# Sandwich block on one core: combine weights spread over partitions by DMA instead of by TensorE, and a third PSUM bank for each up projection

## The chip, the cores and the metric

One core of a Trainium2 chip runs the whole program. The metric is the device time of one execution in microseconds, as a median over executions. The engines are TensorE (PE; its weight loads are PEld), VectorE (DVE), ScalarE (ACT), GpSimd (POOL) and SyncE (SP), which here only issues DMAs.

## The reference, cut to what matters

```python
x = x + layernorm(attention(layernorm(x)))          # x: 8 batches x 512 tokens x 128, 16 heads of 8
# then, on xf = layernorm(x), 4096 tokens x 128:
scores  = softmax(xf @ gate_w.T); orig = scores; scores = scores + gate_b
keep the 2 best of 4 groups (by the sum of their 2 best), then the 2 best of 16 experts
combine = sum over the two of one_hot(idx, 16) * orig at idx      # 4096 x 16, two nonzeros a row
h1 = einsum('td,edi->tei', xf, We1) + be1                          # 16 experts, inner size 64
h3 = einsum('td,edi->tei', xf, We3) + be3
yo = einsum('tei,eid->ted', silu(h1) * h3, We2) + be2
y  = einsum('te,ted->td', combine, yo)
z  = (silu(xf @ ws1 + bs1) * (xf @ ws3 + bs3)) @ ws2 + bs2         # two shared experts as one of 128
x  = x + layernorm(y + z)
```

## The kernel before, in words

All 8 batches go through attention first (a loop over batches, with four groups of four heads in each), then all 8 go through the experts. The change works in the second part, which begins at about 447 us of the profiled span; only one constant is handled in the first.

In the expert part a batch of 512 tokens is one tile: activations lie transposed, channels on partitions and tokens along the free dimension. A batch is nine units, p = 0 to 8 (NP = 9). Unit 0 is the shared expert; each of units 1 to 8 is a pair of routed experts, 64 partitions each. `unit` on TensorE computes for unit p: the up projection h1 into a PSUM bank of `ps_a[0]`, the up projection h3 into one of `ps_a[1]` (each is `three_pass`, three 128x512 matmuls of split fp32 parts, lines 397 to 399), and for p >= 1 a seventh matmul (L615): it multiplies a constant 0/1 matrix `sel` with `cT`, the transposed combine weights, so that the weights of expert 2(p-1) stand on partitions 0 to 63 and those of the next expert on 64 to 127 of a bank `ps_c` (these are the banks `ps_b`). The h1, h3 and `ps_c` banks are double buffered. Then TensorE does `down` for unit p-2 into `ps_y` (three more matmuls), after waiting for `h_split`.

What happens to a unit on the others: ACT reads h1 and writes `silu` (L831, `silu_tile`); DVE computes (h3 + bias) * silu into `gated` (L1168) and `ps_c` * gated into `hbuf` (L1171), both in `hidden`; ACT rounds hbuf to `h_hi` (L838, `hidden_hi`, queued on ACT behind the silu of the next unit); POOL computes hbuf - h_hi into `h_lo` (L1371, `hidden_lower`); these two feed `down`. The order on each engine is written out by hand in a function `expert_batch`.

Between units, `expert_batch` also places: the combine weights of the next batch (DVE `combine`, L1058 and L1060, at p = 1; four TensorE transposes `c_transposes`, L648, after unit 2; ACT `evacuate_c`, L848, ahead of the silu of unit 3), the output of the batch before (ACT `evacuate_y` L842 at p = 2, TensorE `y_transposes` L641 after unit 3, a layernorm on DVE and POOL at p = 4 to 6, the residual sum `finish` L1208 at p = 7), and in batches 0 to 2 the rest of the attention of the last batch and the routing of the last two batches (L985 and others, in batch 2). SP loads `xfT_hi` and `xfT_lo` of coming batches from DRAM (L352, L353, 256 KB each) and stores the output (L357).

In the attention part SP moves slices of `qk_split` from one place in SBUF to another: `place_group` issues ten DMAs for each group of heads, of which four (L333) read 8 partitions twice each and four (L336) read 8 partitions once.

Of the kernel before, what the change touches and what calls it, by code (L numbers as in the profile page):

```python
# [38 lines left out]
P = 128  # L39
# [61 lines left out]
IDENT, MASK, SEL, TRI, REV = 0, P, 2 * P, 2 * P + (NP - 1) * P, 2 * P + (NP - 1) * P + EG * EG  # L101
# [20 lines left out]
def shape_constants():  # L122

    c = np.zeros((P, NCONST), np.float32)
    c[:, IDENT:IDENT + P] = np.eye(P)
    q, k = np.arange(P)[:, None], np.arange(P)[None, :]
    allowed = (k // CHUNK > q // CHUNK) | ((k // CHUNK == q // CHUNK) & (k <= q))
    c[:, MASK:MASK + P] = np.where(allowed, 0.0, MASKED)
    for p in range(NP - 1):
        for col in range(P):  # L130
            for half in range(2):
                c[half * E + 2 * p + col // INTER, SEL + p * P + col] = 1.0
    c[:, TRI:TRI + EG * EG] = (np.arange(EG)[None, :] < np.arange(EG)[:, None]).astype(np.float32).reshape(1, -1)
    c[:, REV:REV + E] = E - np.arange(E)
    for j in range(HG):
        c[ROWS + j, ONES + j] = c[ROWS + HG + j, ONES + j] = 1.0
    return c


def block_kernel(nc, x, w_attn, cols, w13, w2, b13, gate_w, rows, be2, const, out):  # L140
    ctx = ExitStack()
    with ctx:
        def sb(name, shape, dt=F32):
            return ctx.enter_context(nc.sbuf_tensor(name, shape, dt))
# [9 lines left out]
        sel = sb("sel", [P, (NP - 1) * P], F32R)  # L154
# [62 lines left out]
        cT = [kmf[:, 6 + i, :] for i in range(2)]  # L217
        comb = sb("comb", [P, NT, P])
# [12 lines left out]
        ps_h1 = [ps_a[0][:, 512 * i:512 * i + 512] for i in range(2)]  # L231
        ps_h3 = [ps_a[1][:, 512 * i:512 * i + 512] for i in range(2)]
        ps_c = ps_b
# [32 lines left out]
        xf_in = [sem("xf_in0"), sem("xf_in1")]  # L266
        wait_carrier = [sem("wait_carrier_dve"), sem("wait_carrier_pool")]
# [28 lines left out]
        def _(sp):  # L296
# [72 lines left out]
            load_xf(2, 0)  # L369
            save_xf(LAST, use_number(B, "xfT"))  # L370
            sp.wait_ge(xf_saved, 32 * B + 1)

            with sp.Fori(0, B // 2 - 2) as i:
                store_out(i * 2)
                load_xf(i * 2 + 3, 1)
                store_out(i * 2 + 1)
                load_xf(i * 2 + 4, 0)
            store_out(B - 4)
            load_xf(B - 1, 1)
            for b in range(B - 3, B):  # L380
                store_out(b)
# [4 lines left out]
        def _(pe):  # L386
# [210 lines left out]
            def unit(b, p, par, down_prev):  # L597
# [6 lines left out]
                early = isinstance(q, int) and q < 2  # L604
                if not early:
                    pe.wait_ge(silu_done, q - 1)
                three_pass(ps_h1[par], w13_hi[:, 0, p, :], w13_lo[:, 0, p, :], xs_hi, xs_lo
                           ).then_inc(h1_ready, 1)
                if not early:
                    pe.wait_ge(h_done, q - 1)  # L610
                last = three_pass(ps_h3[par], w13_hi[:, 1, p, :], w13_lo[:, 1, p, :], xs_hi, xs_lo)
                if p >= 1:
                    if p == 1:
                        pe.wait_ge(cT_ready, b + 1)
                    last = nc.tensor.matmul(ps_c[par][:, :], sel[:, P * (p - 1):P * p], cT[b_parity(b, par, p)],  # L615
                                            start=True, stop=True)
                last.then_inc(h3_ready, 1)
# [6 lines left out]
            def down(b, p, par):  # L624
# [4 lines left out]
                if p == 1:  # L629
                    c = cT[b_parity(b, par, p)]  # L630
                    nc.tensor.matmul(ps_y[:, :], be_hi[:, :], c, start=False, stop=False)
                    nc.tensor.matmul(ps_y[:, :], be_lo[:, :], c, start=False, stop=False)
# [11 lines left out]
            def c_transposes(b):  # L644

                pe.wait_ge(combine_ready, b + 1)
# [62 lines left out]
        def _(act):  # L709
# [49 lines left out]
            def split_experts(part):  # L759

                if part == 0:
# [4 lines left out]
                    nc.scalar.activation(sel[:, :], cst[:, SEL:TRI], ACT.Identity).then_inc(weights_hi, 1)  # L766
# [59 lines left out]
            def silu_tile(b, p, par):  # L826
# [4 lines left out]
                nc.scalar.activation(silu[p % 3], ps_h1[par], ACT.Silu, bias=b13c[:, 0, p:p + 1]).then_inc(silu_done, 1)  # L831
# [12 lines left out]
            def evacuate_c(b, parity):  # L844
                if not (isinstance(b, int) and b < 2):
                    act.wait_ge(down_done, (b - 1) * NP)
                act.wait_ge(cT_in_psum, b + 1)
                nc.scalar.activation(cT[parity], ps_m[:, :], ACT.Identity).then_inc(cT_ready, 1)  # L848
# [38 lines left out]
        def _(dve):  # L887
# [77 lines left out]
            def split_experts(part):  # L965

                dve.wait_ge(weights_hi, 4 + part)
# [85 lines left out]
            def combine(b):  # L1053
# [4 lines left out]
                nc.vector.tensor_copy(comb[:, :, 0:E].bitcast(F32R), c).then_inc(comb_hi, 1)  # L1058
                dve.wait_ge(comb_hi, b + 1)
# [97 lines left out]
            def hidden(b, p, par):  # L1157

                q = b * NP + p
                dve.wait_ge(silu_done, q + 1)  # L1160
                dve.wait_ge(h3_ready, q + 1)
                if not (isinstance(q, int) and q < 3):
                    dve.wait_ge(h_split, q - 2)
                if p == 0:
                    nc.vector.scalar_tensor_tensor(hbuf[0], ps_h3[par], b13c[:, 1, 0:1], silu[0], ALU.add, ALU.mult
                                                   ).then_inc(h_done, 1)
                    return
                nc.vector.scalar_tensor_tensor(gated[p % 3], ps_h3[par], b13c[:, 1, p:p + 1], silu[p % 3],  # L1168
                                               ALU.add, ALU.mult).then_inc(gated_done, 1)
                dve.wait_ge(gated_done, b * (NP - 1) + p)  # L1170
                nc.vector.tensor_tensor(hbuf[p % 3], ps_c[par][:, :], gated[p % 3], ALU.mult).then_inc(h_done, 1)  # L1171
# [261 lines left out]
```

## Time and profile before

| What | Value |
|---|---|
| median of 3 executions | 656.36 us (651.88 to 657.89) |
| the profiled execution | 655.15 us |
| its span, first to last instruction | 653.3 us |
| mean granted TensorE clock, as a share of 2.4 GHz | 0.952 |
| expert part | from about 447 us to the end, 206 us |

The span is what the views of the profile divide up. The profiled execution took 1.85 us more than its span, and it lies within the range of the other executions. A busy share of an engine says how much of a stretch its instructions covered; whether the engine is what the others wait for must be read from the waits.

### The profile page before, as it was taken

The page shows a single profiled execution, that of the slowest core. Times are in us where ns is not written, and L with a number is a line of the kernel's source. Part 1 is how long each engine was busy: PE and PEld are TensorE (multiplying, and loading weights), DVE is VectorE, ACT ScalarE, POOL GpSimd, SP SyncE. Part 2 cuts the span into 40 slices and gives each one's busy share as a digit, 9 for nine tenths or more (in the row PEclk, how much of TensorE's full clock was granted, in tenths as well). Part 3 has the DMA queues.
Part 4 walks back from the last instruction along what each step waited for, and adds up shares of the span by engine and source line. Part 5 has one row for each costly group of instructions (what it writes and reads, how often), then busy time and mean ns, then how long its engine had stood idle before and what let it go on. Part 6 is the DMA issues. An engine that isn't in the chain of part 4 may idle for free.

```text
span 653.3 us, 12439 instructions
## 1 busy us (share of the span) xinstructions
PE 596.8 (91%) x3688; PEld 389.6 (60%) x3688; DVE 474.3 (73%) x949; ACT 361.6 (55%) x641; POOL 305.6 (47%) x449
## 2 busy tenths in 40 slices
PE   2589999999999999999999999878998879999993
PEld 2355556556556656656656656445876557787772
DVE  3685666886876867877876778894687986767764
ACT  2056666666556656666666666544456345555451
POOL 5713534534633632642642543442474435656553
PEclk9678999999989989999999999969999999999997
DMA  8320210220220210221221223000102011011001
GB/s 270 86 42 15 51 34 16 53 64 15 51 63 5 57 34 32 50 43 36 48 44 36 48 44 102 2 29 4 34 1 81 0 49 49 2 48 48 16 0 33
DMA packets 20717, 28.35 MB, mean 43 GB/s; under 512 B 4272, under 2 KB 9040, under 8 KB 20560
## 3 DMA queue, kind: packets, MB, share of 16 engines
q1 hardware_dynamic: 20688, 28.00, 17.6%
q8 instruction: 14, 0.23, 0.1%
q14 instruction: 15, 0.12, 0.1%
HBM read 9.11 MB, written 6.29 MB: 24 GB/s over the span
## 4 chain that ended last, share of the span: by engine, by line
PE 69%; DVE 13%; POOL 5%; issue 5%; ACT 4%; DMA 1%; SPq 1%; POOLq 0%; ACTq 0%; DVEq 0%
PE ps_b L470 13%; PE ps_o L486 12%; PE ps_a L437 10%; PE ps_a L440 4%; PE ps_a L397 4%; DVE negmax L934 4%; PE ps_a L399 4%; PE ps_a L398 4%; PE ps_m L496 2%; POOL km L1371 2%; DVE after L901 2%; PE ps_o L397 2%; PE ps_o L398 2%; PE ps_o L399 2%; POOL rstd L1251 2%
## 5 line engine op out<-in xcount | busy, mean ns | idle before, releaser
L747 ACT ACTIVATE pt<-ps_b 128x512 f32<-128x512 f32 (+1 forms) x352 | 191.5, 558 | 129.7 <-PE ps_b L470 125.7
L934 DVE TENSOR_REDUCE negmax<-ps_a 128x2 f32<-128x1024 f32 (+2 forms) x192 | 196.9, 1040 | 49.1 <-PE ps_a L440 47.1
L470 PE MATMUL ps_b<-qd,km 104*128 104x256 f32 (+3 forms) x512 | 169.5, 391 | 5.4 <-ACT pt L747 4.3
L1371 POOL TENSOR_TENSOR km<-pt,km 128x512 fp32r<-128x512 f32 x72 | 92.9, 1291 | 91.8 <-ACT km L838 90.8
L470 PEld LDWEIGHTS ps_b<-qd,km 104*128 104x128 f32 x512 | 86.2, 197 | 75.8 <-ACT pt L747 36.9
L437 PE MATMUL ps_a<-km,qd 96*128 96x512 f32 (+1 forms) x352 | 116.2, 405 | 10.6 <-DMA km<-qk_split 7.4
L1274 POOL TENSOR_SCALAR_AFFINE_SELECT pt<-pt 64x512 f32<-64x512 f32 x128 | 88.4, 690 | 76.5 <-ACT pt L747 56.7
L486 PE MATMUL ps_o<-pt,vaug 128*32 128x512 f32 (+3 forms) x1024 | 100.9, 470 | 0.9 <-POOL pt L1279 0.9
L831 ACT ACTIVATE pt<-ps_a,b13c 128x512 f32<-128x512 f32 x72 | 49.4, 688 | 63.1 <-PE ps_a L399 62.2
L1168 DVE SCALAR_TENSOR_TENSOR pt<-ps_a,b13c,pt 128x512 f32<-128x512 f32 x64 | 47.8, 747 | 35.8 <-PE ps_b L615 31.1
L437 PEld LDWEIGHTS ps_a<-km,qd 96*128 96x128 f32 x352 | 64.1, 201 | 15.8 <-issue 7.5
L440 PE MATMUL ps_a<-mask_bf,ident_bf 128*128 128x128 bf16 (+2 forms) x352 | 64.1, 258 | 0.0
L397 PE MATMUL ps_a<-xfT_hi,w_hi 128*128 128x512 f32 x144 | 59.8, 415 | 4.2 <-DVE pt L1171 4.2
L1290 POOL TENSOR_SCALAR shift<-negmax 128x16 fp32r<-128x16 f32 x32 | 7.1, 223 | 117.1 <-DVE negmax L934 117.1
L399 PE MATMUL ps_a<-xfT_hi,w_lo 128*128 128x512 f32 x144 | 57.4, 398 | 0.0
L398 PE MATMUL ps_a<-xfT_lo,w_hi 128*128 128x512 f32 x144 | 57.3, 398 | 0.0
L838 ACT ACTIVATE km<-pt 128x512 fp32r<-128x512 f32 x72 | 44.9, 623 | 17.8 <-DVE pt L1171 17.1
L440 PEld LDWEIGHTS ps_a<-mask_bf,ident_bf 128*128 128x128 bf16 x352 | 22.4, 102 | 47.5 <-issue 47.5
L1171 DVE TENSOR_TENSOR pt<-ps_b,pt 128x512 f32<-128x512 f32 x64 | 44.3, 692 | 2.2
L486 PEld LDWEIGHTS ps_o<-pt,vaug 128*32 128x32 f32 x1024 | 21.0, 110 | 30.0 <-issue 24.3
L1279 POOL MEMSET pt<- 64x512 f32 x64 | 33.2, 518 | 9.9 <-POOL pt L1274 9.9
L397 PE MATMUL ps_o<-km,w_hi 128*128 128x512 f32 x72 | 30.0, 417 | 7.5 <-POOL km L1371 7.5
(151 smaller groups left out, 863.4 us busy)
## 6 DMA issues: line engine op xcount, KB each, us to landing
qd<-qk_split SPq DMA_DIRECT2D x32, 128.0 KB
km<-qk_split SPq DMA_DIRECT2D x128, 32.0 KB
qd<-qk_split SPq DMA_DIRECT2D x32, 64.0 KB
km<-qk_split SPq DMA_DIRECT2D x128, 16.0 KB
xfT_kept<-xfs_hi SPq DMA_DIRECT2D x8, 256.0 KB, 2.1
xfT_kept<-xfs_lo SPq DMA_DIRECT2D x8, 256.0 KB, 2.2
xfT_hi<-xfT_kept SPq DMA_DIRECT2D x8, 256.0 KB, 3.1
xfT_lo<-xfT_kept SPq DMA_DIRECT2D x8, 256.0 KB, 3.3
```

The source lines that it names most:

```text
L397: nc.tensor.matmul(dst, lhs_hi, rhs_hi, start=start, stop=False)
L398: nc.tensor.matmul(dst, lhs_hi, rhs_lo, start=False, stop=False)
L399: return nc.tensor.matmul(dst, lhs_lo, rhs_hi, start=False, stop=stop)
L437: nc.tensor.matmul(bank[:, :, 0:width], qd[0:ROWS, g, P * t:P * t + P], km[0:ROWS, g, js[0]:js[-1] + 1, P * t:T], start=True, stop=False)
L440: last = nc.tensor.matmul(bank[:, :, 0:P], ident_bf[:, :], mask_bf[:, :].unsqueeze(1).broadcast_to([P, len(js), P]), start=False, stop=True)
L470: last = nc.tensor.matmul(bank[:, i * width:i * width + width], km[0:ROWS_SHIFTED, g, j, P * k:P * k + P], qd[0:ROWS_SHIFTED, g, 0:width], ...
L486: last = nc.tensor.matmul(ps_o[32 * j:32 * j + VW, 0:width], vaug[:, k, HG * g + j, :], pt[:, k, j, T - width:T], start=k == NT - 1, stop= ...
L747: nc.scalar.activation(pt[:, k, heads[0]:heads[0] + len(heads), T - width:T], src, ACT.Exp).then_inc(exps_done, 1)
L831: nc.scalar.activation(silu[p % 3], ps_h1[par], ACT.Silu, bias=b13c[:, 0, p:p + 1]).then_inc(silu_done, 1)
L934: nc.vector.tensor_reduce(negmax[:, g % 2, t, heads[0]:heads[0] + len(heads)], src, AX.X, ALU.max, negate=True).then_inc(maxes_done, 1)
L1274: nc.gpsimd.affine_select(out=v, in_=v, compare_op=ALU.is_ge, fill=0.0, base=0, pattern=[[0, 2], [0, HG], [1, CHUNK]], channel_multiplier= ...
L1371: nc.gpsimd.tensor_tensor(h_lo[p % 3], hbuf[p % 3], h_hi[p % 3].bitcast(F32), ALU.subtract).then_inc(h_split, 1)
```

## The change

The matrix `sel` and its matmul L615 go. DVE's `combine` writes the weights once more, unsplit, into 16 further columns of `comb`; ACT, in `evacuate_c`, now first copies their transpose (partitions 32 to 47 of the PSUM tile, 16 x 512 fp32) into a double-buffered tile `cf`, and SP spreads them: for each batch and each p = 1 to 8, two DMAs, each reading one partition of `cf` (512 fp32, 2 KB) 64 times and writing 64 partitions of a buffer `cb[p-1]`. That is 16 DMAs of 128 KB for each batch and 128 in all. A `cb` buffer is filled again for the next batch once its unit of this batch is done (`h_done`); those of units 1 to 3 are issued after unit 3. On DVE `hidden` multiplies first `cb` * silu (both operands in SBUF), after waiting for silu and for the DMA pair, and then (h3 + bias) * that. The banks `ps_b` become a third bank for h1 and for h3, so that units use bank p % 3 and TensorE waits for silu and `h_done` of three units before instead of two. Core of the diff:

```diff
-        sel = sb("sel", [P, (NP - 1) * P], F32R)
+        cb = [kmf[:, 8 + i, :].bitcast(F32) for i in range(NP - 1)]
+        cf = [ptf[2 * E:3 * E, 12 + i, :] for i in range(2)]
...
-        ps_h1 = [ps_a[0][:, 512 * i:512 * i + 512] for i in range(2)]
-        ps_h3 = [ps_a[1][:, 512 * i:512 * i + 512] for i in range(2)]
-        ps_c = ps_b
+        ps_h1 = [ps_a[0][:, 512 * i:512 * i + 512] for i in range(2)] + [ps_b[0][:, :]]
+        ps_h3 = [ps_a[1][:, 512 * i:512 * i + 512] for i in range(2)] + [ps_b[1][:, :]]
...
+            def spread_c(b, parity, first, after_last):
+                for p in range(first, after_last):
+                    if isinstance(b, int) and b == 0:
+                        sp.wait_ge(c_kept, 1)
+                    elif p == 1 or p > 3:
+                        sp.wait_ge(h_done, (b - 1) * NP + (max(p, 3) + 1))
+                    for e in range(2):
+                        own = cf[parity][2 * (p - 1) + e:2 * (p - 1) + e + 1, :]
+                        sp.dma_start(cb[p - 1][INTER * e:INTER * (e + 1), :],
+                                     own.unsqueeze(1).broadcast_to([1, INTER, T])).then_inc(cb_in[p - 1], 16)
+
+            def batch_transfers(b, parity):
+                if not (isinstance(b, int) and (b == 0 or b == LAST)):
+                    load_xf(b + 1, 1 - parity)
+                if not (isinstance(b, int) and b == LAST):
+                    spread_c(b + 1, 1 - parity, 1, 8)
+                if not (isinstance(b, int) and b == 0):
+                    store_out(b - 1)
+                if not (isinstance(b, int) and b == LAST):
+                    spread_c(b + 1, 1 - parity, 8, NP)
...
-                early = isinstance(q, int) and q < 2
+                early = isinstance(q, int) and q < 3
                 if not early:
-                    pe.wait_ge(silu_done, q - 1)
-                three_pass(ps_h1[par], w13_hi[:, 0, p, :], w13_lo[:, 0, p, :], xs_hi, xs_lo
+                    pe.wait_ge(silu_done, q - 2)
+                three_pass(ps_h1[p % 3], w13_hi[:, 0, p, :], w13_lo[:, 0, p, :], xs_hi, xs_lo
                            ).then_inc(h1_ready, 1)
                 if not early:
-                    pe.wait_ge(h_done, q - 1)
-                last = three_pass(ps_h3[par], w13_hi[:, 1, p, :], w13_lo[:, 1, p, :], xs_hi, xs_lo)
-                if p >= 1:
-                    if p == 1:
-                        pe.wait_ge(cT_ready, b + 1)
-                    last = nc.tensor.matmul(ps_c[par][:, :], sel[:, P * (p - 1):P * p], cT[b_parity(b, par, p)],
-                                            start=True, stop=True)
-                last.then_inc(h3_ready, 1)
+                    pe.wait_ge(h_done, q - 2)
+                three_pass(ps_h3[p % 3], w13_hi[:, 1, p, :], w13_lo[:, 1, p, :], xs_hi, xs_lo).then_inc(h3_ready, 1)
...
-                    nc.scalar.activation(sel[:, :], cst[:, SEL:TRI], ACT.Identity).then_inc(weights_hi, 1)
...
+                nc.scalar.activation(cf[parity], ps_m[2 * E:3 * E, :], ACT.Identity).then_inc(c_kept, 1)
                 nc.scalar.activation(cT[parity], ps_m[:, :], ACT.Identity).then_inc(cT_ready, 1)
...
+                nc.vector.tensor_copy(comb[:, :, 2 * E:3 * E], c).then_inc(combine_ready, 1)
...
                 dve.wait_ge(silu_done, q + 1)
+                gate = silu[p % 3]
+                if p >= 1:
+                    dve.wait_ge(cb_in[p - 1], b * 32 + 32)
+                    gate = gated[p % 3]
+                    nc.vector.tensor_tensor(gate, cb[p - 1], silu[p % 3], ALU.mult).then_inc(gated_done, 1)
+                    dve.wait_ge(gated_done, b * (NP - 1) + p)
                 dve.wait_ge(h3_ready, q + 1)
                 if not (isinstance(q, int) and q < 3):
                     dve.wait_ge(h_split, q - 2)
-                if p == 0:
-                    nc.vector.scalar_tensor_tensor(hbuf[0], ps_h3[par], b13c[:, 1, 0:1], silu[0], ALU.add, ALU.mult
-                                                   ).then_inc(h_done, 1)
-                    return
-                nc.vector.scalar_tensor_tensor(gated[p % 3], ps_h3[par], b13c[:, 1, p:p + 1], silu[p % 3],
-                                               ALU.add, ALU.mult).then_inc(gated_done, 1)
-                dve.wait_ge(gated_done, b * (NP - 1) + p)
-                nc.vector.tensor_tensor(hbuf[p % 3], ps_c[par][:, :], gated[p % 3], ALU.mult).then_inc(h_done, 1)
+                nc.vector.scalar_tensor_tensor(hbuf[p % 3], ps_h3[p % 3], b13c[:, 1, p:p + 1], gate, ALU.add, ALU.mult
+                                               ).then_inc(h_done, 1)
```

## Rows read from the trace of the kernel before

**Rows 1.** Busy time by stretch: PE, PEld, DVE, ACT, POOL, clock, DMA share, GB/s.

```profile
447.00:500.00 53.00, 51.11 (x246) 41.18 (x247) 38.68 (x90) 29.49 (x47) 28.10 (x25) 1.00 0.09 29
500.00:535.00 35.00, 25.81 (x107) 18.47 (x106) 31.05 (x71) 15.49 (x26) 14.07 (x12) 1.00 0.11 32
535.00:640.00 105.00, 104.83 (x466) 83.37 (x464) 74.02 (x152) 56.32 (x93) 60.80 (x53) 1.00 0.09 26
```

**Rows 2.** Groups by line, 540 to 620 us: busy, mean ns, idle before, releaser.

```profile
L1371 POOL TENSOR_TENSOR km<-pt,km 128x512 fp32r<-128x512 f32 x32 | 41.4, 1294 | 32.5 <-ACT km L838 31.9 <-POOL rstd L1251 0.6
L831 ACT ACTIVATE pt<-ps_a,b13c 128x512 f32<-128x512 f32 x33 | 22.7, 689 | 34.4 <-PE ps_a L399 34.0
L1168 DVE SCALAR_TENSOR_TENSOR pt<-ps_a,b13c,pt 128x512 f32<-128x512 f32 x29 | 21.7, 749 | 18.7 <-PE ps_b L615 18.4
L1171 DVE TENSOR_TENSOR pt<-ps_b,pt 128x512 f32<-128x512 f32 x29 | 20.1, 692 | 1.0
L1208 DVE TENSOR_TENSOR pt<-pt,xall 128x512 f32<-128x512 f32 x4 | 2.7, 684 | 0.0
L848 ACT ACTIVATE km<-ps_m 128x512 fp32r<-128x512 f32 x3 | 1.8, 600 | 2.6 <-PE ps_m L648 2.6
```

**Rows 3.** One unit of batch 5 in order of time: start, us.

```profile
564.39 0.40 PE L399 MATMUL ps_a<-xfT_hi,w_lo 128*128 128x512 f32 x1
564.83 0.69 ACT L831 ACTIVATE pt<-ps_a,b13c 128x512 f32<-128x512 f32 x1 [1.12 <-PE ps_a L399]
565.42 0.62 ACT L838 ACTIVATE km<-pt 128x512 fp32r<-128x512 f32 x1
566.11 1.30 POOL L1371 TENSOR_TENSOR km<-pt,km 128x512 fp32r<-128x512 f32 x1 [1.03 <-ACT km L838]
567.66 0.39 PE L615 MATMUL ps_b<-km,sel 128*128 128x512 f32 x1
567.89 0.40 PE L397 MATMUL ps_o<-km,w_hi 128*128 128x512 f32 x1
```

**Rows 4.** POOL and DVE together in the routing of batch 2.

```profile
509.77 1.49 DVE L985 TENSOR_TENSOR wa<-wa 128x32 f32<-128x32 f32 x2
509.93 1.28 POOL L1371 TENSOR_TENSOR km<-pt,km 128x512 fp32r<-128x512 f32 x1 [1.09 <-ACT km L838]
```

**Rows 5.** The issues of SP for one group of heads (first, third, fourth).

```profile
210.46 0.62 SPq L324 DMA_DIRECT2D qd<-qk_split  x1
...
211.75 0.75 SPq L333 DMA_DIRECT2D km<-qk_split  x1
212.55 0.65 SPq L336 DMA_DIRECT2D km<-qk_split  x1
```

**Rows 6.** Sizes of those issues, from the page's part 6.

```profile
qd<-qk_split SPq DMA_DIRECT2D x32, 128.0 KB
km<-qk_split SPq DMA_DIRECT2D x128, 32.0 KB
...
xfT_kept<-xfs_hi SPq DMA_DIRECT2D x8, 256.0 KB, 2.1
```

**Rows 7.** Short stretches with one kind of transfer; the last two numbers matter.

```profile
211.70:212.30 0.60, 0.60 (x7) 0.44 (x4) 0.00 (x0) 0.60 (x2) 0.45 (x2) 1.00 0.79 130
212.40:212.70 0.30, 0.30 (x5) 0.30 (x5) 0.04 (x1) 0.30 (x2) 0.25 (x1) 1.00 0.89 294
216.00:216.50 0.50, 0.50 (x4) 0.29 (x2) 0.45 (x1) 0.16 (x1) 0.40 (x1) 1.00 0.45 61
16.50:17.00 0.50, 0.50 (x6) 0.50 (x5) 0.32 (x1) 0.15 (x1) 0.50 (x1) 1.00 1.01 424
245.00:246.20 1.20, 1.20 (x14) 0.71 (x7) 0.79 (x5) 0.73 (x2) 0.19 (x1) 1.00 1.00 379
```

**Rows 8.** First combine weights on ACT, last unit's L615 and the last DVE instruction.

```profile
446.43 0.60 ACT L848 ACTIVATE km<-ps_m 128x512 fp32r<-128x512 f32 x1 [1.31 <-PE ps_m L648]
...
638.73 0.39 PE L615 MATMUL ps_b<-km,sel 128*128 128x512 f32 x1
639.22 0.75 DVE L1168 SCALAR_TENSOR_TENSOR pt<-ps_a,b13c,pt 128x512 f32<-128x512 f32 x1
...
649.88 0.69 DVE L1208 TENSOR_TENSOR pt<-pt,xall 128x512 f32<-128x512 f32 x1
```

**Rows 9.** The one preparation of the constant that goes.

```profile
L766 ACT ACTIVATE sel<-cst x1: 1042/1042/1042, 43.9 to 43.9; 128x1024 fp32r<-128x1024 f32 x1
```

More of the change, by code:

```diff
@@ L97, in use_number @@
     return b * len(USES) + (after_first - len(USES) + USES.index(name))
-IDENT, MASK, SEL, TRI, REV = 0, P, 2 * P, 2 * P + (NP - 1) * P, 2 * P + (NP - 1) * P + EG * EG
+IDENT, MASK, TRI, REV = 0, P, 2 * P, 2 * P + EG * EG
 ONES = REV + E
@@ L128, in shape_constants @@
     c[:, MASK:MASK + P] = np.where(allowed, 0.0, MASKED)
[L129 to L132, printed above, removed]
     c[:, TRI:TRI + EG * EG] = (np.arange(EG)[None, :] < np.arange(EG)[:, None]).astype(np.float32).reshape(1, -1)
@@ L266, in block_kernel @@
         xf_in = [sem("xf_in0"), sem("xf_in1")]
+        c_kept = sem("c_kept")
+        cb_in = [sem(f"cb_in{p}") for p in range(1, NP)]
         wait_carrier = [sem("wait_carrier_dve"), sem("wait_carrier_pool")]
@@ L368, in _ @@
             save_xf(B - 2, use_number(LAST, "xfT"))
-            load_xf(2, 0)
+            def spread_c(b, parity, first, after_last):
[17 more added lines that the diff above has]
+                    spread_c(b + 1, 1 - parity, 8, NP)
+            spread_c(0, 0, 1, NP)
+            for b in range(2):
+                batch_transfers(b, b % 2)
             save_xf(LAST, use_number(B, "xfT"))
@@ L373, in _ @@
             with sp.Fori(0, B // 2 - 2) as i:
[L374 to L381, printed above, removed]
+                batch_transfers(i * 2 + 2, 0)
+                batch_transfers(i * 2 + 3, 1)
+            for b in range(B - 2, B):
+                batch_transfers(b, b % 2)
+            store_out(LAST)
             sp.wait_ge(stored, 16 * B + 1)
@@ L629, in down @@
                 if p == 1:
+                    pe.wait_ge(cT_ready, b + 1)
                     c = cT[b_parity(b, par, p)]
@@ L644, in c_transposes @@
             def c_transposes(b):
-                pe.wait_ge(combine_ready, b + 1)
+                pe.wait_ge(combine_ready, b * 2 + 2)
                 for t in range(NT):
@@ L830, in silu_tile @@
                     act.wait_ge(h_done, q - 2)
-                nc.scalar.activation(silu[p % 3], ps_h1[par], ACT.Silu, bias=b13c[:, 0, p:p + 1]).then_inc(silu_done, 1)
+                nc.scalar.activation(silu[p % 3], ps_h1[p % 3], ACT.Silu, bias=b13c[:, 0, p:p + 1]).then_inc(silu_done, 1)
             def hidden_hi(b, p):
@@ L965, in split_experts @@
             def split_experts(part):
-                dve.wait_ge(weights_hi, 4 + part)
+                dve.wait_ge(weights_hi, 3 + part)
                 if part == 0:
```

## The prediction

> **What bounds the kernel now.** I read the stretches of the expert part first, because a mean over the span mixes two parts. In 535 to 640 us TensorE is busy for 104.83 of 105 us at full clock, DVE for 74, POOL for 61, ACT for 56 [rows 1]. So from batch 3 on TensorE is the bound. In 500 to 535 us, batch 2 with its routing, DVE is busy 31.05 of 35 us and TensorE only 25.81: there DVE is the bound and a shorter TensorE queue gives nothing. In 447 to 500 us TensorE is at 51.11 of 53. The groups by line say the same: DVE's L1168 sat idle 18.4 us for TensorE's L615, ACT's L831 34.0 us for TensorE's L399 [rows 2]. Successive full-clock matmuls start 0.23 us apart (567.66 and 567.89, [rows 3]); that is what one costs. The DMA queues are nearly idle here, 9% of their engines and 26 to 29 GB/s [rows 1]. The change spends exactly that idle resource, so the question is what a transfer of its kind costs, and I read the transfers of the attention part for it.
>
> **What the change takes from TensorE.** Eight L615 a batch, 64 in all: 64 x 0.23 = 14.7 us, at most. Those of batch 2 (8 x 0.23 = 1.8) lie under DVE, so 12.9 us could be had if nothing else became late.
>
> **What holds the rest of a unit together.** After L399 of an h1 starts at 564.39, silu starts at 564.83, L838 of the unit before at 565.42, POOL's L1371 at 566.11, and it ends at 567.41; the `down` that wants it starts at 567.89 [rows 3]. So the chain h1, silu, h_hi, h_lo takes 3.02 us, and TensorE fills that time with 15 matmuls, 3.50 us: the slack is 0.48. The change takes two L615 out of those 15, leaving 3.03 us of work beside a chain of 3.02. The slack is gone; what is late next is POOL's result, and a part of the 0.23 us a unit is given back as waiting. The third bank relieves waits that aren't among the larger ones in rows 2, so I cost it at nothing; it would help only where DVE is more than two units behind.
>
> **ACT.** `evacuate_c` gets a second instruction like L848, 0.60 us [rows 2], in front of silu of unit 3. With the slack gone I count 8 x 0.55 = 4.4 us of delay (none at the least, if ACT's idle time covers it). L766, 1.04 us of ACT, goes [rows 9], in the first batch of attention: nothing to 1 us.
>
> **DVE.** L1168 0.749 and L1171 0.692 become a product of two SBUF tiles, for which L1208 with 0.684 stands [rows 2], and one like L1168: no change in length. But the product has both operands in SBUF. In the routing a pair of L985 on 128x32 took 1.49 us, beside a POOL L1371 that ran from 509.93 to 511.21, and ended with it [rows 4]; L1208's kind, when it meets a running L1371 (1.294 us, more than half of each unit), may be held up by up to 1.3 us. In steady flow the product falls just ahead of L1371, so it costs POOL some 0.1 us a unit. Bounds: 0 to 1.3 us a unit. The further copy in `combine` is 0.2 us a batch, in DVE's idle time.
>
> The Trainium skill, "SBUF — State Buffer", section "Who interferes with whom", says that a DVE instruction with two SBUF inputs and a GpSimd instruction that reads SBUF exclude each other for a whole instruction; rows 4 agree.
>
> **The transfers.** Each reads one partition of 2 KB 64 times and writes 128 KB. The issues cost SP 0.62 to 0.75 us each for SBUF to SBUF [rows 5]; 16 make 10 to 12 us a batch, below the 21 to 22 us that a batch takes, and nothing but xfT loads and stores waits behind them on SP. So issuing is hidden, if a transfer itself is.
>
> No row shows a transfer with one source partition. The nearest ones are these. The 32 KB transfers (L333) have 8 source partitions, each read twice; in a stretch that holds one of them the queues moved 61 GB/s [rows 6, 7]. A 128 KB transfer (L324) from 32 source partitions ran with 130 GB/s, and with the next one beside it 294 [rows 7]. Loads of weights and stores over 128 partitions reach 424 and 379 GB/s with all 16 DMA engines busy [rows 7]. The rate falls with the number of partitions at the far end: 424, 294, 61. All 16 engines reading the same 2 KB is the end of that series.
>
> Bounds. Fastest, and then hidden: as L324, 128 KB at 130 to 294 GB/s, 0.45 to 1.0 us. As an 8-partition source as a whole, 131,072 bytes / 61 GB/s = 2.15 us. As one engine's share of the best stretch, that is, readers of one partition queue and are served at the pace of one engine, 424 / 16 = 26.5 GB/s: 4.95 us; at 21.2 GB/s (a fifth less), 6.18 us. As one partition's share of the 8, 61 / 8 = 7.6 GB/s: 17 us. I take 4.95: 16 readers that must come to one place are nearest to one engine's stream, and a place that serves 128 readers at 424 GB/s has no reason to serve one partition with several times a sixteenth of that.
>
> The Trainium skill, "SBUF — State Buffer", section "Door 1: The DMA port swizzle (why `[64,N]` ≈ `[32,N]`)", says that eight partitions share one of 16 DMA ports and that partitions 0 to 3 alone were measured at 27.6 GB/s. By it a transfer would take 4.75 us, and all 128 608 us instead of 633. It speaks against this change; the fall from 424 to 61 GB/s agrees in direction, though 61 GB/s over what would be two ports is slightly above the page's rate, and no row shows one port alone.
>
> **The sum.** At 4.95 us a transfer a batch needs 16 x 4.95 = 79 us of one queue, against 22 us of other work. DVE stops at `cb_in` of each unit; behind that wait on its queue stand `h_done`, the layernorm and `finish`, and so ACT, POOL, `down`, and SP's next spread. The queue does not run empty: when unit 3's pair has landed, those of units 4 to 8 are already issued, and units 1 to 3 of the next batch follow. So the transfers run end to end:
> - `cf` is there at 446.43 + 0.60 = 447.05; a first issue at 210.46 moved data from 211.70, 1.25 us later [rows 5, 7, 8]: start 448.3
> - 128 transfers x 4.95: 633.6
> - on the same queue 6 batches of loads, 8 stores, two saves, some 22 transfers of 256 KB at 379 GB/s, 0.69 us each, less the last store: 14.5
> - after the last pair, the tail as before, from the wait of the last L1168 (639.2) to the end of the span (653.3): 14.1 [rows 8]
> - around the span: 1.85
>
> Sum 448.3 + 633.6 + 14.5 + 14.1 + 1.85 = 1112, where the profiled execution took 655.15 (1.2 below the median, nothing at this size). TensorE's 12.9 us and all of the smaller terms vanish under the transfers. Predicted 1112. With 2.15 us a transfer it is 448.3 + 275 + 14.5 + 14.1 + 1.9 = 754; with 6.18 us, 1270.
>
> **Rivals.**
> - Faster: the spread is hidden. It needs a pair of transfers in less than a unit, so one in at most 1.1 us; an L324 does that. Then TensorE's saving counts: 655.2 - 12.9 + 0 to 4.4 for ACT = 642 to 647. For it: 16 engines share the reads and 2 KB pieces are what L324 moves. Against it: the series of rates, and the slack of 0.48 us that goes. Chance 0.05.
> - No change: hidden too, but the ring through POOL takes over. The chain is 3.02 + 0.1 for the shared access + 0.16 from POOL's end to `down`; with the five matmul steps from there to the next h1's last (1.16) two units take 4.44 instead of 20 x 0.233 = 4.66. That is 0.11 a unit, 64 of them 7.0, less 4.4 on ACT: 652 to 656. Chance 0.09.
> - Slower, but by a little: a transfer takes 1.3 to 1.6 us, so that 16 and the other loads are some 23 to 28 us a batch: 665 to 705. It needs a rate between L324's and L333's. Chance 0.03.
> - Far slower: 61 / 8 GB/s to a partition, or all 64 pieces on few engines: 448 + 128 x 17 = over 2,600. Chance 0.03.
> - My forecast, the transfers bound the part at 2.15 to 6.18 us each: 0.80.
>
> That the third bank alone helps isn't a rival: TensorE's larger waits are not for banks.
>
> **How the numbers follow.** A measurement of this kernel can tell about 1% from no change, 6.6 us. Faster by more than that: 0.05; within it 0.09; slower 0.03 + 0.80 + 0.03 = 0.86. The range is that of the forecast's bounds, 750 (2.15 us each) to 1270 (6.18). It leaves out 0.05 + 0.09 + 0.03 below and 0.03 above, 2 in 10.
>
> **What would show it.** In the profile after: DVE idle before the product cb * silu, released by DMA, for most of the span's second part; the DMA share near 1.0 there, at 26 or 27 GB/s; TensorE busy for less than a third of it, and its granted clock perhaps at the lower of its two levels, because it stands idle; 128 transfers landing 5 us apart. If instead transfers land within a microsecond or two and L1371 releases `down`, the no-change case holds. The forecast fails if the reads of one partition are served in parallel.

## The result

| | before | changed |
|---|---|---|
| median of 4 executions | 654.38 us (651.88 to 657.89) | 1008.34 us (1005.45 to 1012.81) |
| span of the profiled execution | 653.3 us | 1003.6 us |
| mean granted TensorE clock | 0.952 | 0.80 |

The ratio is 1.5437, 95% interval 1.5376 to 1.5498. The change made the kernel 54% slower, 354 us. A time given below without a range is that of a single execution; the others are medians of undisturbed executions, and their ratios are taken to the kernel before as measured beside them (medians 651.86 to 654.98 us), so ratios and not times are what to compare across them.

### The profile after

Busy time by stretch of the changed kernel, with the columns of [rows 1]:

```profile
447.00:500.00 53.00, 23.36 (x88) 17.34 (x89) 10.50 (x24) 13.07 (x20) 7.63 (x6) 0.77 0.85 31
500.00:985.00 485.00, 237.39 (x672) 167.74 (x671) 134.36 (x297) 94.32 (x152) 95.11 (x84) 0.66 0.87 42
```

Two numbers changed places. TensorE had 104.83 of 105 us in [rows 1]; now it has 237 of 485. The DMA share went from 0.09 to 0.87. A reader who looks at GB/s alone would call the DMA engines idle, 31 to 42 GB/s where the first fortieth of the same span, with the loads of the weights, has 189. The share says that their time is used; the two together say that each piece takes long.

The longest waits of 500 to 985 us: who waited for whom, us in total, times, longest.

```profile
POOL km L1387 <- ACT km L852: 383.3, 64, 14.4
DVE pt L1181 <- DMA km<-pt: 308.2, 58, 8.4
ACT km L852 <- DVE pt L1186: 299.3, 52, 8.7
PEld ps_o L417 <- POOL km L1387: 170.5, 42, 8.0
```

Read from the bottom this is one chain: TensorE's `down` waits for POOL, POOL for ACT's h_hi, ACT for DVE's h, and DVE's product L1181 for the DMA pair. Only the last of these has no engine behind it.

The transfers in the page's part 6: size, and the median from issue to landing:

```profile
km<-pt SPq DMA_DIRECT2D x128, 128.0 KB, 15.1
```

15.1 us isn't the length of a transfer, it is its place in a queue. The pace is read from DVE, whose products start when a pair has landed. Units 1 to 6 of one batch:

```profile
665.35 0.69 DVE L1181 TENSOR_TENSOR pt<-km,pt 128x512 f32<-128x512 f32 x1 [6.17 <-DMA km<-pt]
...
673.69 0.69 DVE L1181 TENSOR_TENSOR pt<-km,pt 128x512 f32<-128x512 f32 x1 [6.42 <-DMA km<-pt]
...
683.58 0.69 DVE L1181 TENSOR_TENSOR pt<-km,pt 128x512 f32<-128x512 f32 x1 [8.41 <-DMA km<-pt]
...
689.46 0.69 DVE L1181 TENSOR_TENSOR pt<-km,pt 128x512 f32<-128x512 f32 x1 [4.40 <-DMA km<-pt]
...
698.88 0.69 DVE L1181 TENSOR_TENSOR pt<-km,pt 128x512 f32<-128x512 f32 x1 [6.61 <-DMA km<-pt]
...
704.78 0.69 DVE L1181 TENSOR_TENSOR pt<-km,pt 128x512 f32<-128x512 f32 x1 [4.42 <-DMA km<-pt]
```

From unit 2 on the steps are 9.9, 5.9, 9.4, 5.9 us. They alternate, with a period of two pairs, that is of four transfers, four partitions of `cf`. (`cf` lies on partitions 32 to 47, so units 1 and 2 read one group of four, 32 to 35, units 3 and 4 the next.) This pattern set the experiments. The short steps are those inside a group, to units 4 and 6, and not those at its change; why they fall there stays open.

The beginning and the end of the run of transfers:

```profile
447.61 0.59 ACT L862 ACTIVATE pt<-ps_m 16x512 f32<-16x512 f32 x1 [1.31 <-PE ps_m L663]
448.23 115.47 SPq L377 DMA_DIRECT2D km<-pt  x30
...
988.75 0.69 DVE L1181 TENSOR_TENSOR pt<-km,pt 128x512 f32<-128x512 f32 x1 [4.43 <-DMA km<-pt]
```

The first data move some 1.25 us after the first issue (as in [rows 5, 7]), at 449.5 (from 449.0 to 449.5 the DMA share is 0.27, in the next half microsecond 1.03); the last product starts at 988.75. Less 14.5 us for loads and stores, 524.8 us for 128 transfers are 4.10 us each, 32 GB/s. SP's issues, 0.62 to 0.75 us in [rows 5], now last 4.7 us in the median. SP waited 2.8 us in all for `h_done`, so the queue was hardly ever kept waiting by DVE.

### The profile page after: what moved, and what is told of

Same layout as the page of the kernel before. It is cut to its first block, busy times and chain, and to the rows that moved or that the text cites. A ratio compares the mean times of both kernels' runs of the same rounds, so it can differ in the third digit from the quotient of the medians.

```text
span 1003.6 us, 12542 instructions
## 1 busy us (share of the span) xinstructions
PE 674.0 (67%) x3624; PEld 430.4 (43%) x3624; DVE 478.0 (48%) x957; ACT 366.5 (37%) x648; POOL 305.3 (30%) x449
## 2 busy tenths in 40 slices
DMA packets 30958, 44.61 MB, mean 44 GB/s; under 512 B 6320, under 2 KB 11216, under 8 KB 30800
## 4 chain that ended last, share of the span: by engine, by line
SPq 38%; PE 32%; DMA 12%; DVE 9%; issue 5%; POOL 2%; ACT 2%; ACTq 0%; POOLq 0%; DVEq 0%
SPq L377 35%; DMA km<-pt 10%; PE ps_b L490 8%; PE ps_o L506 7%; PE ps_a L457 7%; DVE negmax L949 3%; PE ps_a L460 3%; PE ps_m L516 1%; DVE after L916 1%; SPq L351 1%; DMA xfT_kept<-xfs_lo 1%; PE ps_m L424 1%; POOL rstd L1267 1%; PE ps_b L473 1%; DVE bst L906 1%
## 5 line engine op out<-in xcount | busy, mean ns | idle before, releaser
L1181 DVE TENSOR_TENSOR pt<-km,pt 128x512 f32<-128x512 f32 x64 | 44.5, 695 | 348.9 <-DMA km<-pt 348.9
L417 PE MATMUL ps_o<-km,w_hi 128*128 128x512 f32 x72 | 45.2, 627 | 168.3 <-POOL km L1387 168.3
L417 PE MATMUL ps_a<-xfT_hi,w_hi 128*128 128x512 f32 x96 | 54.5, 568 | 77.5 <-DMA xfT_lo<-xfT_kept 77.5
L417 PEld LDWEIGHTS ps_o<-km,w_hi 128*128 128x128 f32 x72 | 18.3, 255 | 196.1 <-POOL km L1387 193.1
L417 PEld LDWEIGHTS ps_a<-xfT_hi,w_hi 128*128 128x128 f32 x96 | 26.6, 277 | 86.3 <-issue 61.7
L845 ACT ACTIVATE pt<-ps_a,b13c 128x512 f32<-128x512 f32 x48 | 32.4, 678 | 78.0 <-PE ps_a L419 77.7
L418 PE MATMUL ps_a<-xfT_lo,w_hi 128*128 128x512 f32 x96 | 50.9, 530 | 0.0
L419 PE MATMUL ps_a<-xfT_hi,w_lo 128*128 128x512 f32 x96 | 50.1, 522 | 0.0
L1186 DVE SCALAR_TENSOR_TENSOR pt<-ps_a,b13c,pt 128x512 f32<-128x512 f32 x48 | 36.0, 751 | 27.2 <-PE ps_a L419 21.5
## 6 DMA issues: line engine op xcount, KB each, us to landing
km<-pt SPq DMA_DIRECT2D x128, 128.0 KB, 15.1
```

The costliest lines, as they stand in the source:

```text
L417: nc.tensor.matmul(dst, lhs_hi, rhs_hi, start=start, stop=False)
L418: nc.tensor.matmul(dst, lhs_hi, rhs_lo, start=False, stop=False)
L419: return nc.tensor.matmul(dst, lhs_lo, rhs_hi, start=False, stop=stop)
```

## The experiments

Twelve kernels. The edits are against the changed kernel unless said otherwise.

### Is it the transfers, and what is the rest worth

**Without the transfers.**

```diff
+        stand_in = w13_hi[:, 0, 0:4, :].rearrange("p a b -> p (a b)").bitcast(F32)
             def spread_c(b, parity, first, after_last):
+                return
...
-                    dve.wait_ge(cb_in[p - 1], b * 32 + 32)
-                    nc.vector.tensor_tensor(gate, cb[p - 1], silu[p % 3], ALU.mult)
+                    nc.vector.tensor_tensor(gate, stand_in, silu[p % 3], ALU.mult)
```

> The changed kernel without the 128 spread transfers and without DVE's wait for them; the product on DVE takes a constant SBUF tile of the same shape in place of the spread weights, so the combine weights are missing from the routed experts. Theory (the transfers alone make the change slow, all else is worth little): near the kernel before, 647 to 657 us, with DVE no longer waiting for DMA. If the rest of the change is what costs, it stays far above, over 700. What is left is what the change could have won with free transfers: 642 to 647 if TensorE's saved matmuls count, 652 to 657 if the chain through POOL and ACT's second copy take them back.

Measured 661.86 us (660.1 to 664.67), ratio to the kernel before 1.0126 (1.0081 to 1.0171). The other 346 us lie in the transfers. But the rest isn't worth little: with 64 matmuls fewer on TensorE and free transfers the kernel is still slower than before. The expected 647 to 657 was missed; the cause is taken up below.

**Half of the transfers.**

```diff
-                    for e in range(2):
+                    for e in range(1):
...
-                    dve.wait_ge(cb_in[p - 1], b * 32 + 32)
+                    dve.wait_ge(cb_in[p - 1], b * 16 + 16)
```

> Only the first transfer of each pair, 64 in all; DVE waits for that one (the odd experts' halves keep old contents). Theory (the transfers run end to end and set the time): 449.5 + 64 x 4.1 to 4.9 + 14.5 + 17 = 743 to 795 us. If something else in the new order of waits sets the time, less than a third of the added 354 us goes.

Measured 706.26 us, below the range. Of the 346 us between 1008.34 and 661.86, 302 are gone with half of the transfers, so the time isn't linear in their number. The 64 that are left aren't hidden: DVE still waited for DMA 43.6 us in all, in 32 waits, which is what this kernel is above the one without transfers, and the DMA share from 535 to 640 us is still 0.81. Worked out as above (span 704.4 us, start 449.5, loads and stores 14.5, tail 14.9), they come to 3.5 us each, at most, since SP also waited 58.9 us for `h_done` here. The assumption of a fixed pace of 4.1 to 4.9 us is what failed, and the rotating sources below show why the pace isn't fixed.

### What makes a transfer slow: the source

**64 source partitions, each read once.**

```diff
-                        own = cf[parity][2 * (p - 1) + e:2 * (p - 1) + e + 1, :]
                         sp.dma_start(cb[p - 1][INTER * e:INTER * (e + 1), :],
-                                     own.unsqueeze(1).broadcast_to([1, INTER, T])).then_inc(cb_in[p - 1], 16)
+                                     stand_in[0:INTER, :]).then_inc(cb_in[p - 1], 16)
```

> The same 128 transfers of 128 KB in 2 KB pieces, same waits and destinations, but each reads 64 different partitions of a constant tile once, in place of one partition 64 times (the weights are not the right ones then). Theory (16 DMA engines queue at the one place that serves a partition, 4.1 us a transfer): a transfer falls to about 1 us and hides, 648 to 665 us. Rival (number or size of pieces, the destination, or SP's issue is what is slow): stays near 1008.

Measured 666.46 us, 1.5 above the range. Same bytes, number of packets (30958 in the whole run), destinations, issues and waits, and 342 us less. A landing comes 2.4 us after the issue instead of 15.1:

```profile
km<-w_hi SPq DMA_DIRECT2D x128, 128.0 KB, 2.4
```

Number and size of pieces, the destination and SP's issue are ruled out.

**One source partition for all transfers.**

```diff
-                        own = cf[parity][2 * (p - 1) + e:2 * (p - 1) + e + 1, :]
+                        own = cf[parity][0:1, :]
```

> The same 128 transfers, but all read the first row of the weights, one and the same partition (all experts get the weights of expert 0). In the changed kernel pairs landed alternately 9.4 to 9.9 and 5.5 to 7.6 us apart, which I read as transfers overlapping where the source moves from one group of four partitions to the next. Theory (limit at the source): no overlap is left, 4.9 us each, 449.5 + 627 + 14.5 + 17 = 1108 us. Rival (the pace is that of the DMA engines' reading of small pieces, whatever the source): 1008.

Measured 1089.32 us, 2% below the 1108. Of this kernel, DVE's products in a batch:

```profile
704.09 0.69 DVE L1181 TENSOR_TENSOR pt<-km,pt 128x512 f32<-128x512 f32 x1 [7.75 <-DMA km<-pt]
...
713.87 0.69 DVE L1181 TENSOR_TENSOR pt<-km,pt 128x512 f32<-128x512 f32 x1 [8.30 <-DMA km<-pt]
...
723.69 0.69 DVE L1181 TENSOR_TENSOR pt<-km,pt 128x512 f32<-128x512 f32 x1 [8.35 <-DMA km<-pt]
```

The alternation is gone: 9.8 us a pair, and 9.6 in batch 0, so 4.8 to 4.9 us a transfer, 27 GB/s.

**Four partitions of one group.**

```diff
+                        r = (2 * (p - 1) + e) % 4
+                        own = cf[parity][r:r + 1, :]
```

> The same 128 transfers, reading in turn the first four rows of the weights, four partitions of one group (the experts get wrong rows). Theory (limit at a group of four partitions): as with one partition alone, 4.9 us each, 1108 us. Rival (limit at the single partition): successive transfers read different partitions as in the changed kernel, so 1008 or less.

Measured 1092.02 us, the same as with one partition. In batch 0 its pairs also stand 9.6 to 9.8 us apart. Different partitions of a group of four don't help each other, so the limit isn't at the partition.

**A new group with each transfer.**

```diff
+                        n = 2 * (p - 1) + e
+                        r = 4 * (n % 8) + 64 * (n // 8)
+                        own = stand_in[r:r + 1, :]
```

> The same 128 transfers, each still reading one partition 64 times, but of a constant tile, and each successive one from another group of four partitions (0, 4, ... 28, 64, 68, ... 92). Theory (limit is at a group of four partitions, and successive transfers overlap only across groups): faster than the changed kernel, between 2.0 and 3.9 us each, 740 to 980 us. Rival (limit at the single partition, so the changed kernel with its ever new partitions overlapped already): the same as the changed kernel, 1008.

Measured 754.53 us. Each transfer still reads one partition 64 times. The first products of batch 0:

```profile
455.14 0.69 DVE L1184 TENSOR_TENSOR pt<-km,pt 128x512 f32<-128x512 f32 x1 [5.23 <-DMA km<-w_hi]
459.14 0.69 DVE L1184 TENSOR_TENSOR pt<-km,pt 128x512 f32<-128x512 f32 x1 [1.67 <-DMA km<-w_hi]
463.09 0.69 DVE L1184 TENSOR_TENSOR pt<-km,pt 128x512 f32<-128x512 f32 x1 [2.47 <-DMA km<-w_hi]
```

They start 4.0 us apart (455.14 to 483.42 us for seven pairs), 2.0 us a transfer, 65 GB/s. Neighbours in the queue overlap if they read from different groups. So the series is: always the same group 4.8 to 4.9 us, a new group each fourth transfer (the change) 4.1, a new group each second (the half kernel) 3.5, a new group each time 2.0. An estimate from the first two fits the others: a change of group saves 4 x (4.85 - 4.1) = 3.0 us, which makes (2 x 4.85 - 3.0) / 2 = 3.35 us for the third and 4.85 - 3.0 = 1.85 for the last. One thing differs besides the group: this run reads a tile of weights and not `cf`. No run reads one fixed partition of that tile, so that the tile is the reason isn't excluded by a run of its own; against it stand the alternation inside `cf` and the fit of the half kernel, which reads `cf`.

The Trainium skill, "SBUF — State Buffer", section "Door 1: The DMA port swizzle (why `[64,N]` ≈ `[32,N]`)", gives one port to four neighbouring partitions (and the four that lie 32 further) and a measured 27.6 GB/s for it; the 4.8 us of these runs are 27.3 GB/s. Agreement is within 1 to 3%. Here it is the reading side that is limited, since only the source was changed. That the four partitions 32 further share the port no run here shows.

**16 source partitions, each read four times.**

```diff
+                                     stand_in[0:16, :].unsqueeze(1).broadcast_to([16, 4, T])).then_inc(cb_in[p - 1], 16)
```

> The same transfers, each reading 16 partitions of a constant tile 4 times (weights wrong). With a limit of 26.8 GB/s at each group of four partitions, four groups make 107 GB/s, 1.2 us a transfer, 19.6 us a batch, with the other loads just about a batch's time: 650 to 690 us. With a limit at single partitions it is hidden: 648 to 662.

Measured 664.49 us: hidden, inside the first range. The two ranges of the expectation overlap, and the time alone, 2.5 us above the second, doesn't choose between them; the DMA share does. Four groups are enough, but only just: DVE waited for a transfer five times, 4.9 us in all, and from 535 to 640 us the queues are at 0.90 of their time for 119 GB/s, the share of the kernel with one source partition:

```profile
535.00:640.00 105.00, 95.82 (x408) 72.57 (x407) 77.22 (x145) 58.20 (x94) 60.32 (x49) 0.98 0.90 119
```

With 64 source partitions the same stretch moved 115 GB/s at a share of 0.48. So the limit at the groups is visible before it costs anything.

### The same spread through DRAM

```diff
+        c_dram = nc.dram_tensor("c_dram", [E, B * T], F32, kind="Internal").ap()
...
+                    if p == 1:
+                        sp.dma_start(c_dram[:, batch_of(b, T)], cf[parity]).then_inc(c_saved, 16)
+                        sp.wait_ge(c_saved, b * 16 + 16)
...
+                        r = 2 * (p - 1) + e
+                        own = c_dram[r:r + 1, batch_of(b, T)]
```

> Full computation. Each batch's 16 rows go to DRAM first, one 32 KB store that SP waits for, and the same 128 transfers read a row 64 times from DRAM in place of SBUF. If one SBUF partition as the source is the cause: a transfer takes 0.7 to 1.1 us, hides, and the time is that of the kernel without transfers plus 0 to 3 us for the first batch, 647 to 660. If reading the same 2 KB again and again is slow from any memory: over 700.

Measured 665.66 us (660.45 to 666.75), ratio to before 1.0184 (1.0125 to 1.0243). Reading the same 2 KB 64 times is no trouble in DRAM; a transfer lands 3.4 us after its issue, and DVE waited for one only once, 1.4 us. With the full computation the loss falls from 54% to 1.8%. The range of 647 to 660 was missed as it was for the kernel without transfers: with that one's 661.86 plus 0 to 3 us it would have been 662 to 665.

### Why free transfers don't make it faster

**Without ACT's additional copy** (against the kernel without transfers):

```diff
-                nc.scalar.activation(cf[parity], ps_m[2 * E:3 * E, :], ACT.Identity).then_inc(c_kept, 1)
```

> As the kernel without transfers (weights missing from the result) and also without ACT's additional copy of them (16x512, 0.59 us a batch). If that copy delays silu of unit 3 as I costed it, up to 4.4 us are won against the kernel without transfers: 657 to 661. If something else releases there: no difference, 662.

Measured 660.66 us (659.35 to 661.76), ratio to before 1.0136 (1.0113 to 1.0158) against 1.0126 with the copy. The intervals overlap nearly whole, and a gain of 4.4 us (0.7%) lies outside them: the copy costs nothing that can be measured.

**The product with one SBUF operand** (against the kernel without transfers):

```diff
-                    nc.vector.tensor_tensor(gate, stand_in, silu[p % 3], ALU.mult)
+                    nc.vector.tensor_scalar(gate, silu[p % 3], b13c[:, 1, p:p + 1], None, ALU.mult)
```

> As the kernel without transfers, but the product on DVE multiplies silu with a per-partition constant in place of a tile, so it reads one SBUF tile instead of two (weights missing from the result). If DVE's product and POOL's subtraction shut each other out because both read two SBUF tiles, L1388's mean returns from 1.358 to 1.29 us, and the time falls to 653 to 658. If the chain alone is the limit, 660 to 662. The one-input product may itself be shorter than 0.69 us, which adds to the gain.

Measured 656.32 us (654.23 to 657.28), ratio 1.0062 (1.0042 to 1.0082) against 1.0126 (1.0081 to 1.0171): about half of the loss is gone, though the two intervals just touch. The groups of 550 to 630 us, first of the kernel without transfers, then of this one:

```profile
L1388 POOL TENSOR_TENSOR km<-pt,km 128x512 fp32r<-128x512 f32 x32 | 43.4, 1358 | 29.5 <-ACT km L854 28.9 <-POOL rstd L1268 0.3
L1182 DVE TENSOR_TENSOR pt<-w_hi,pt 128x512 f32<-128x512 f32 x29 | 23.3, 805 | 16.7 <-ACT pt L847 16.7
```

```profile
L1388 POOL TENSOR_TENSOR km<-pt,km 128x512 fp32r<-128x512 f32 x34 | 44.9, 1322 | 32.1 <-ACT km L854 30.8 <-DVE mv L912 0.8 <-POOL rstd L1268 0.3
```

POOL's subtraction is 1.294 in [rows 2], 1.358 beside the product of two SBUF tiles and 1.322 here, not the expected 1.29; the product is 0.805 where L1208 was 0.684. These means hide two kinds of product. Most take 0.69 us, as the median of the run does, and those that meet a running subtraction up to 1.77. The clearest pairs, first of the kernel before, then of one without transfers (that of the next experiment), then of this one:

```profile
563.79 1.29 POOL L1371 TENSOR_TENSOR km<-pt,km 128x512 fp32r<-128x512 f32 x1 [1.94 <-ACT km L838]
564.26 0.69 DVE L1171 TENSOR_TENSOR pt<-ps_b,pt 128x512 f32<-128x512 f32 x1
...
511.42 1.30 POOL L1397 TENSOR_TENSOR km<-pt,km 128x512 fp32r<-128x512 f32 x1 [2.73 <-ACT km L863]
511.60 1.68 DVE L1191 TENSOR_TENSOR pt<-w_hi,pt 128x512 f32<-128x512 f32 x1
...
566.01 1.30 POOL L1388 TENSOR_TENSOR km<-pt,km 128x512 fp32r<-128x512 f32 x1 [0.81 <-ACT km L854]
566.14 1.44 DVE L1182 TENSOR_SCALAR pt<-pt,b13c 128x512 f32<-128x512 f32 x1
```

With one operand in PSUM the product takes its 0.69 us (691 to 694 ns in all 64 of the kernel before) inside the subtraction. With two in SBUF it ends 0.56 us after the subtraction does: it was held. The one-operand product is held too, ending 0.27 us after it, where its median is 0.49. So this run doesn't remove the blocking, as its expectation assumed; it makes the product shorter (0.541 us in the mean), and how much of the gain is less blocking it doesn't say.

**h1 of the next unit ahead of h3** (against the kernel without transfers, and against the one through DRAM). The third bank allows it; silu is then ready long before h3.

```diff
+            def up1(b, p, odd):
...
...
             def unit(b, p, par, down_prev):
+                if isinstance(b, int) and (b, p) == (0, 0):
+                    up1(0, 0, 0)
+                if p < NP - 1:
+                    up1(b, p + 1, odd)
+                elif not (isinstance(b, int) and b == LAST):
+                    up1(b + 1, 0, 1 - odd)
-                three_pass(ps_h1[p % 3], w13_hi[:, 0, p, :], w13_lo[:, 0, p, :], xs_hi, xs_lo
-                           ).then_inc(h1_ready, 1)
```

> As the kernel without transfers (a constant tile in place of the spread weights, which are missing from the result), with the same reordering of h1 ahead of h3. Chain theory: 640 to 646 us. Rival (shared access of DVE and POOL): 655 to 660. The difference to the version through DRAM prices the transfers once they are hidden: 0 to 3 us.

> Full computation: the weights go through DRAM, and TensorE issues the h1 of the next unit ahead of the h3 of this one (h1(p+1), h3(p), down(p-2)), which the third bank allows; nothing else moves. In the kernel without transfers TensorE waits for POOL's result: from the last matmul of an h1 to the down that needs it there are only 13 matmuls of 0.23 us for a chain of 3.02 us. With silu a unit ahead the chain begins at the end of h3 instead, DVE, ACT, POOL 0.4 + 0.75 + 0.7 + 1.3 = 3.2 us, beside 18 matmuls, 4.2 us. If that chain is what eats the saving, TensorE becomes the bound again and the 12.9 us count: 642 to 648 us, faster than the kernel before. If DVE and POOL excluding each other is what limits, it stays at 655 to 662.

Measured: without transfers 654.56 us (652.69 to 657.59), ratio 1.0039 (1.0022 to 1.0056); through DRAM, full computation, 657.24 us (655.64 to 660.01), ratio 1.0083 (1.0059 to 1.0107). Compared by ratios, the order of issue gives back about two thirds of the 1.3% and half of the 1.8%. Neither reaches the range of the chain theory; the first lies just below the rival's, the second in it. In the later batches the chain theory holds in part. ACT's `evacuate_y`, once a batch, starts at these times (us):

```
before              475.39 501.67 533.58 555.80 578.04 600.27 622.50 643.76
without transfers   475.80 504.70 538.46 560.64 583.30 605.72 628.39 650.14
the same, h1 ahead  477.65 505.56 539.34 560.69 582.06 603.44 624.83 646.02
```

Each row is one execution. The attention part ahead of them, the same but for one constant, ends up to 5 us apart from trace to trace, so only distances within a row count. From the third mark to the seventh a batch takes 22.23 us before, 22.48 without transfers and 21.37 with h1 ahead: in steady batches the reordered kernel is 0.86 us a batch faster than before, where the eight matmuls that went are 1.86 us. From the first mark to the third, where DVE also has the attention's rest and the routing, it takes 61.7 us against 58.2, and so gives back 3.5 us, all of the 3.4 us that the four steady batches won. One reason that the trace offers is DVE. Its product with h1 ahead, in 550 to 630 and then in 500 to 538 us:

```profile
L1191 DVE TENSOR_TENSOR pt<-w_hi,pt 128x512 f32<-128x512 f32 x31 | 29.9, 964 | 10.3 <-ACT pt L856 10.3
```

```profile
L1191 DVE TENSOR_TENSOR pt<-w_hi,pt 128x512 f32<-128x512 f32 x10 | 10.2, 1022 | 2.7 <-ACT pt L856 2.6
```

A product that needs 0.69 us takes 0.96 to 1.02 on the average, up to 1.40 in the first stretch and 1.77 in the second, and DVE is busy for 86.75 of 105 us (535 to 640) where it was 74.02 in [rows 1]. From the first mark to the third the 17 products take 17.8 us, where the 17 L1171 of the kernel before took 11.8. That these 6 us are what keeps this version from winning is argued, not shown, and one run speaks against it: with the one-operand product, whose 16 take 12.0 us there, the same distance is still 61.0 us. The granted clock was below full in parts of that stretch (0.94 and 0.89 with one operand, 0.94 and 0.95 with h1 ahead, from mark to mark; 1.00 before), but the reordered kernel through DRAM takes 62.0 us with a clock of 1.00 between its first two marks, so the clock isn't the whole either. What costs the 3.5 us stays open; a reordered kernel with the one-operand product wasn't tried. No version here beats the kernel before; the best with the full computation is 0.8% slower.

## Why the prediction was right

**Direction and mechanism: right.** The forecast was that the transfers bound the expert part because 16 engines read one place. The waits, the DMA share and the runs with other sources show it. The measured 1008.34 us lie 9% below the 1112, inside 750 to 1270, a wide range that any price from 2.15 to 6.18 us a transfer would have met.

**The price of a transfer: a term mis-sized.** The sum took 4.95 us, one sixteenth of the best stretch's 424 GB/s. Where all read one place a transfer takes 4.8 to 4.9 us, so the choice among the bounds was good to 3%. The reason given for it, the pace of one DMA engine, isn't what the runs show: with a new group each time the same engines, each transfer again from one partition, move 65 GB/s. No row of the kernel before shows that a sixteenth of the full rate is also the rate of a group of four; that the two agree was luck as far as those rows go. What failed is the step that "the transfers run end to end": they overlap where the source passes to another group of four partitions, and the mean is 4.10 us. 128 x 0.85 = 109 us is the whole difference to the sum (1112 less the 1005 of the profiled execution is 107; to the median it is 104). The other terms: start 449.5 instead of 448.3; tail 14.9 instead of 14.1; loads and stores were not measured apart, and the 4.10 us rests on their 14.5.

**"A place that serves 128 readers at 424 GB/s has no reason to serve one partition with several times a sixteenth."** This held, and the place is a group of four partitions, not a partition: the same four rows in turn were as slow as one. The bound of 17 us, one partition's share of an 8-partition transfer, was never a limit: at 27 GB/s for each group of four, the 8 partitions of that transfer, two groups at least, would give 54 GB/s (an estimate), near the 61 that were read.

**TensorE, in the profile after.** Forecast for less than a third of the part busy, and perhaps at the lower clock. It is busy for 237 of 485 us, 49%: the first half was wrong, the second right. The two belong together: the mean granted clock was 0.66 in that stretch, between the two levels of 1.2 and 2.4 GHz, with waits for POOL of up to 7.5 us, and an h1 matmul that took 0.40 us in the kernel before takes 0.63 in the median. I had counted the work at full clock. It costs next to nothing here, since the queue was hardly kept waiting (2.8 us for `h_done`). DMA share "near 1.0" was 0.87, with 42 instead of 26 GB/s over the stretch, since loads and overlap are in it.

**The smaller terms, hidden in this result and laid open by the run without transfers.** The slack of 0.48 us that the change removes: right. From 550 to 630 us TensorE's weight loads waited there for POOL's result 20 times, 12.2 us in all; in the kernel before six times, 1.5 us in all. Part of that lay beside running matmuls; the matmuls themselves waited 5.4 us there, and not at all before. The shared access of DVE and POOL, bounded at 0 to 1.3 us a unit and set at 0.1: mis-sized. The product alone is longer by 0.12 us in the mean (0.27 with h1 ahead), POOL's subtraction by 0.06. A single held product lasts up to 1.1 us longer, within the bound. ACT's second copy at 4.4 us: wrong, it costs nothing measurable. The no-change rival, 652 to 656, would thus have been about 662, slower by 1.3% (0.8 to 1.7): given hidden transfers, faster had too high a chance, and same sat at its own edge of 1%. TensorE's "12.9 us that could be had" weren't to be had in this order of issue.

**The third bank at nothing.** Not measured apart: no run has only two banks. With h1 issued ahead, which the third bank allows, the steady batch is 0.86 us shorter than before.

## What to carry to other kernels

Cost a DMA by how many groups of four partitions its SBUF source touches, not by its bytes alone: one row to 64 partitions runs at 27 GB/s, while the same from DRAM, or from 16 partitions in four groups, hides. Before taking work off a busy engine, count the chain that runs beside it; here 0.48 us of slack stood under a saving of 0.47, and the saved matmuls showed only once the order of issue had changed, and then in part. On DVE a product of two SBUF tiles beside a POOL instruction that reads SBUF isn't the same price as one that reads PSUM: up to 1.77 us against 0.69.

## What the runs showed of the hardware that was not expected

- Transfers that stand next to each other in one queue overlap if their sources are in different groups of four partitions: 2.0 us each instead of 4.8, although the DMA share is already 0.90 when all read one partition (455 to 460 us of that run, 27 GB/s).
- DMA share and GB/s part when the source is narrow: 0.87 with 42 GB/s here, 1.01 with 424 in [rows 7].
- A full queue shows on the issuing engine: 4.7 us in the median for an issue from SP, against 0.62 to 0.75 in [rows 5], and the loads of the next batch's xfT wait there too; from 500 to 985 us TensorE waited for such a load six times, 77.5 us in all, up to 17.4 us at a time.
- A DVE instruction held by POOL can be told from a slow one by its median: 0.69 us in the median, 0.81 in the mean and 1.77 at the most for the product without transfers, all within 3 ns of 0.69 for L1171 of the kernel before.
